# Expert tiles on TensorE: weights addressed in place by a register instead of through a ring of copies

**Profile.** How to read it: one execution, slowest core, us unless ns; L and a number is a source line. 1 busy time by engine, 2 the same in 40 slices (tenths; PEclk the granted TensorE clock), 3 DMA queues, 4 the chain that set the end, 5 groups by cost and what they waited for, 6 DMA issues and landing times.

```text
span 590.1 us, 12830 instructions
## 1 busy us (share of the span) xinstructions
PE 393.4 (67%) x4002; PEld 312.8 (53%) x4002; DVE 406.8 (69%) x1043; ACT 256.6 (43%) x612; POOL 264.5 (45%) x277
## 2 busy tenths in 40 slices
PE   6692573168776998777869819718899788983000
PEld 2372462135445887666757607517777677872000
DVE  4468787868886887676778698656777477778321
ACT  2276166143442666455535415315665456651000
POOL 6000047777730000277307777767730077502773
PEclk9856556569998999999995555559999799996555
DMA  9953013214443998799951123125987579963322
GB/s 245 408 214 90 2 63 103 86 45 135 139 117 121 292 296 283 229 302 297 294 163 46 56 88 132 55 80 197 309 296 252 200 239 296 312 234 92 96 71 62
DMA packets 108292, 103.79 MB, mean 176 GB/s; under 512 B 10256, under 2 KB 88160, under 8 KB 108256
## 3 DMA queue, kind: packets, MB, share of 16 engines
q1 hardware_dynamic: 42336, 58.17, 28.9%
q10 hardware_dynamic: 57408, 28.32, 16.2%
q0 software_dynamic: 8512, 16.85, 9.5%
HBM read 34.53 MB, written 32.51 MB: 114 GB/s over the span
## 4 chain that ended last, share of the span: by engine, by line
PE 40%; DVE 30%; ACT 8%; issue 8%; DMA 5%; POOL 5%; ACTq 2%; SPq 2%; POOLq 0%; DVEq 0%
POOL records L366 5%; PE ps L654 4%; PE ps L563 4%; PE ps L579 3%; PE ps L565 3%; DVE hidden L1185 3%; PE ps L564 3%; DVE hidden_lo L1198 3%; DMA row_ring<-rows 3%; PE ps L581 2%; PE ps L580 2%; DVE hidden_lo L1196 2%; ACT hidden L795 2%; ACT hidden L791 2%; PE ps L432 2%
## 5 line engine op out<-in xcount | busy, mean ns | idle before, releaser
L353 POOL DMA_INDIRECT rows<-rows_hl,slot_index x128 | 131.2, 1025 | 110.8 <-DVE slot_index L1093 72.4
L366 POOL DMA_INDIRECT records<-expert_out,slot_index x96 | 92.1, 959 | 118.8 <-DMA expert_out<-y_rows 90.4
L579 PE MATMUL ps<-record_ring,hidden_hi 128*128 128x128 f16 x432 | 81.9, 222 | 26.9 <-DVE hidden_lo L1198 18.5
L563 PE MATMUL ps<-xt,record_ring 128*128 128x256 f16 x312 | 86.5, 277 | 9.9 <-ACT xt L784 8.6
L564 PE MATMUL ps<-xt,record_ring 128*128 128x256 f16 x312 | 86.4, 277 | 0.0
L565 PE MATMUL ps<-xt,record_ring 128*128 128x256 f16 x312 | 86.3, 277 | 0.0
L784 ACT COPY xt<-ps 128x512 f16<-128x512 f16 x108 | 62.8, 586 | 46.3 <-PE ps L542 21.8
L581 PE MATMUL ps<-record_ring,hidden_lo 128*128 128x128 f16 x432 | 81.4, 221 | 0.0
L580 PE MATMUL ps<-record_ring,hidden_hi 128*128 128x128 f16 x432 | 81.3, 221 | 0.0
L366 POOL DMA_INDIRECT xT<-expert_out,slot_index x32 | 30.9, 965 | 87.5 <-DMA expert_out<-y_rows 78.0
L1185 DVE SCALAR_TENSOR_TENSOR hidden<-ps,record_ring,hidden 128x256 f32<-128x256 f32 x96 | 42.0, 480 | 39.9 <-ACT hidden L795 39.8
(11 more groups left out here) (216 smaller groups left out, 992.6 us busy)
## 6 DMA issues: line engine op xcount, KB each, us to landing
record_ring<-records SPq DMA_DIRECT2D x48, 418.0 KB
record_ring<-records SPq DMA_DIRECT2D x60, 256.0 KB, 2.9
row_ring<-rows ACTq DMA_DIRECT2D x54, 256.0 KB, 3.4
expert_out<-y_rows ACTq DMA_DIRECT2D x54, 256.0 KB, 2.5
rows<-cond_w SPq DMA_DIRECT2D x2, 3840.0 KB, 17.6
record_ring<-in_L_ffn_w SPq DMA_DIRECT2D x28, 128.0 KB, 2.6
x_rows<-in_x SPq DMA_DIRECT2D x8, 256.0 KB, 4.9
rows<-rows_hl,slot_index POOLq DMA_INDIRECT x128
```

The costliest lines, as they stand in the source:

```text
L353: nc.gpsimd.indirect_dma_start(rows_d[g], bass.IndirectOffsetOnAxis(ap=idx[:, l, k, b:b + 1], axis=0), hl[:, b, :], None).then_inc(s_scat[ ...
L366: nc.gpsimd.indirect_dma_start(gathered(l, b)[:, k, :], None, y_d[g], bass.IndirectOffsetOnAxis(ap=idx[:, l, k, b:b + 1], axis=0)).then_in ...
L563: pe.matmul(o, wh, xt[:, b, 0, :], start=True, stop=False, skip_group_check=True)
L579: pe.matmul(o, hh4[:, slot, f:f + P], w2h, start=(c == 0), stop=False, skip_group_check=True)
```

**Timings so far.**

| | before |
|---|---|
| median of three runs | 589.9 us |
| span of the profiled execution | 590.1 us |
| TensorE matmul busy | 393.4 us (67%) |
| VectorE busy | 406.8 us (69%) |
| ScalarE busy | 256.6 us (43%) |
| GpSimd busy | 264.5 us (45%) |
| queue q1 (holds the record copies) | 58.17 MB, 28.9% of 16 engines |
| record copies | 60 of 256 KB, 48 of 418 KB |

**Reference program.**

```python
# layer 0, after the attention pooling of x: h (4096 tokens x 128)
gates = softmax(xf @ router_w); top_v, top_i = top_k(gates, 2)      # normalised over the two
routed[e] = silu((xf * rsqrt(mean(xf**2) + eps) * rms_w[e]) @ w1[e]) @ w2[e]      # 14 experts
x = x + sum_e masked[:, e] * routed[e] + shared
# layer 1, after x @ W[cat_ids] + b[cat_ids]
g = xf @ gate_w[e] + gate_b[e]; u = xf @ up_w[e] + up_b[e]          # 8 experts
y[e] = (silu(g) * u) @ down_w[e] + down_b[e]
x = x + sum_e probs[:, e] * y[e]                                     # top 2 of 8
```

**Change tried.** SyncE no longer copies records. TensorE reads the expert of the tile from `te` into a register, once for tile_D and once for tile_U, and both address the resident record `rec` by that register. The biases of layer 1 (8 values per partition) are still copied for each tile, into a new ring `bring` of four slots, and ScalarE instead of TensorE waits for that copy. Weight values, matmul shapes and their order are the same.

```diff
--- before.py
+++ after.py
@@ -128,6 +128,7 @@
         wc = sb("cond_w", [P, B, 2 * D], F16)
         rowr = sb("row_ring", [P, RRING, HALVES, 2 * D], F16)
         xt = sb("xt", [P, 2, 2, SLOTS], F16)
+        bring = sb("bias_ring", [P, WRING, DB_AT - BIAS_AT], F16)
         hf = sb("hidden32", [P, 2, 4 * SLOTS])
         hh = sb("hidden_hi", [P, 2, 4 * SLOTS], F16)
         hlo = sb("hidden_lo", [P, 2, 4 * SLOTS], F16)
@@ -280,35 +281,32 @@
                     sp.dma_start(raw1[:, e % 2, 3 * F + j * D:3 * F + j * D + D],
                                  cW[bass.ds(c, 1), :, :].rearrange("a p d -> (a p) d")).then_inc(s_raw1[e % 2], 16)
 
-            def records(l, g):
-
-                rec, nrec, s = (rec0, REC0, L[0]) if l == 0 else (rec1, REC1, L[1])
-                base, tm = g * TM[l], TM[l]
-
-                def load_record(i, j):
+            def biases(g):
+
+                base, tm = g * TM[1], TM[1]
+
+                def load_bias(i, j):
 
                     off = WRING * i if type(i) is not int else 0
                     slot = (base + j) % WRING
-                    e = sp.value_load(te[0:1, l, g, bass.ds(j + off, 1)], min_val=0, max_val=NEXP[l] - 1)
-                    sp.wait_ge(s["D"], base + j + 1 + off)
-                    sp.dma_start(wr[:, slot, 0:nrec].bitcast(I32),
-                                 rec[:, bass.ds(e, 1), :].rearrange("p a c -> p (a c)").bitcast(I32)).then_inc(
-                                     s["w"][slot], 16)
-                sp.wait_ge(s_idx[l], g + 1)
+                    e = sp.value_load(te[0:1, 1, g, bass.ds(j + off, 1)], min_val=0, max_val=E1 - 1)
+                    sp.wait_ge(L[1]["h"], base + j + 1 + off)
+                    sp.dma_start(bring[:, slot, :].bitcast(I32),
+                                 rec1[:, bass.ds(e, 1), BIAS_AT:DB_AT].rearrange("p a c -> p (a c)").bitcast(I32)).then_inc(
+                                     L[1]["w"][slot], 16)
+                sp.wait_ge(s_idx[1], g + 1)
                 loops = tm // WRING
                 with sp.Fori(0, loops) as turn:
                     for j in range(WRING):
-                        load_record(turn, j)
+                        load_bias(turn, j)
                 for j in range(WRING * loops, tm):
-                    load_record(0, j)
+                    load_bias(0, j)
 
             sp.wait_ge(s_rec1, E1)
             sp.wait_ge(s_dbrow, 32)
             sp.wait_ge(s_credit, 1)
             for g in range(G):
-                records(0, g)
-            for g in range(G):
-                records(1, g)
+                biases(g)
             for q in range(NQ):
                 sp.wait_ge(s_x1, B + QB * (q + 1))
                 sp.dma_start(out[QB * q:QB * q + QB].rearrange("b p d -> p b d"),
@@ -550,22 +548,21 @@
             def n_turn(n):
                 return n[1]
 
-            def tile_U(l, n, slot, b):
+            def tile_U(l, n, b, w):
                 s = L[l]
                 pe.wait_ge(s["xt"], val(n) + 1 + CREDIT)
-                pe.wait_ge(s["w"][slot], 16 * (n_turn(n) + 1))
                 pe.wait_ge(s["silu" if l == 0 else "h"], val(n) + 3)
                 for m in range(1 + l):
                     for c in range(FC):
                         o = bank(2 + 2 * b + m)[:, c * SLOTS:(c + 1) * SLOTS]
                         at = 2 * F * m + c * P
-                        wh, wl = wr[:, slot, at:at + P], wr[:, slot, at + F:at + F + P]
+                        wh, wl = w[:, at:at + P], w[:, at + F:at + F + P]
                         pe.matmul(o, wh, xt[:, b, 0, :], start=True, stop=False, skip_group_check=True)
                         pe.matmul(o, wh, xt[:, b, 1, :], start=False, stop=False, skip_group_check=True)
                         mm = pe.matmul(o, wl, xt[:, b, 0, :], start=False, stop=True, skip_group_check=True)
                 mm.then_inc(s["U"], 1)
 
-            def tile_D(l, n, slot, b):
+            def tile_D(l, n, slot, b, w):
                 s = L[l]
                 pe.wait_ge(s["lo"], val(n) + 1 + CREDIT)
                 pe.wait_ge(s["y"], val(n) + 3)
@@ -574,19 +571,29 @@
                     o = bank(6 + b)[:, h * D:h * D + D]
                     for c in range(FC):
                         at = at0 + 2 * D * c
-                        w2h, w2l = wr[:, slot, at:at + D], wr[:, slot, at + D:at + 2 * D]
+                        w2h, w2l = w[:, at:at + D], w[:, at + D:at + 2 * D]
                         f = c * SLOTS + h * P
                         pe.matmul(o, hh4[:, slot, f:f + P], w2h, start=(c == 0), stop=False, skip_group_check=True)
                         pe.matmul(o, hh4[:, slot, f:f + P], w2l, start=False, stop=False, skip_group_check=True)
                         mm = pe.matmul(o, hlo4[:, slot, f:f + P], w2h, start=False,
                                        stop=(c == FC - 1 and l == 0), skip_group_check=True)
                     if l == 1:
-                        mm = pe.matmul(o, ones16[:, :], wr[:, slot, DB_AT:DB_AT + D], start=False, stop=True,
+                        mm = pe.matmul(o, ones16[:, :], w[:, DB_AT:DB_AT + D], start=False, stop=True,
                                        skip_group_check=True)
                 mm.then_inc(s["D"], 1)
 
             def tiles(l, g):
                 base, tm = g * TM[l], TM[l]
+                pe.wait_ge(s_idx[l], g + 1)
+                if l == 1 and g == 0:
+                    pe.wait_ge(s_rec1, E1)
+                    pe.wait_ge(s_dbrow, 32)
+                rec = rec0 if l == 0 else rec1
+
+                def weights(i):
+
+                    e = pe.value_load(te[0:1, l, g, bass.ds(i, 1)], min_val=0, max_val=NEXP[l] - 1)
+                    return rec[:, bass.ds(e, 1), :].rearrange("p a c -> p (a c)")
 
                 def num(i):
                     return (base + i, (base + i) // WRING), (base + i) % WRING, (base + i) % 2
@@ -597,10 +604,10 @@
                         tile_T(l, n, slot, b)
                     if i >= 2:
                         n, slot, b = num(i - 2)
-                        tile_D(l, n, slot, b)
+                        tile_D(l, n, slot, b, weights(i - 2))
                     if 0 <= i < tm:
                         n, slot, b = num(i)
-                        tile_U(l, n, slot, b)
+                        tile_U(l, n, b, weights(i))
                 for i in range(-1, 2):
                     step(i)
                 loops = (tm - 3) // WRING
@@ -610,8 +617,9 @@
                             k = base + 2 + j + d
                             return (WRING * turn + k, turn + k // WRING), k % WRING, k % 2
                         tile_T(l, *at(1))
-                        tile_D(l, *at(-2))
-                        tile_U(l, *at(0))
+                        tile_D(l, *at(-2), weights(WRING * turn + j))
+                        n, _, b = at(0)
+                        tile_U(l, n, b, weights(WRING * turn + 2 + j))
                 for i in range(2 + loops * WRING, tm + 2):
                     step(i)
 
@@ -784,9 +792,11 @@
                     nc.scalar.copy(xt[:, b, :, :].rearrange("p k s -> p (k s)"),
                                    bank16(b)[:, 0:2 * SLOTS]).then_inc(s["xt"], 1)
 
-                def silu(n, b, slot):
+                def silu(n, b, slot, filled):
                     act.wait_ge(s["U"], n + 1 + CREDIT)
                     act.wait_ge(s["lo"], n + 3)
+                    if l == 1:
+                        act.wait_ge(s["w"][slot], 16 * (filled + 1))
                     if l == 0:
                         nc.scalar.activation(hf[:, b, 0:FC * SLOTS], bank(2 + 2 * b), ACT.Silu,
                                              scale=INV).then_inc(s["silu"], 1)
@@ -840,7 +850,7 @@
                     if ok(-2) and l == 1:
                         y_copy(n + off, n, turn)
                     if ok(0):
-                        silu(n + 2 + off, n % 2, (n + 2) % WRING)
+                        silu(n + 2 + off, n % 2, (n + 2) % WRING, (n + 2) // WRING + turn)
                     if ok(1) and (n + 3) % 2 == 1:
                         if loop or i0 + 4 < tm:
                             load_rows(g, i0 + 4, turn)
@@ -861,7 +871,7 @@
                     step(i, 0)
 
             def bias_of(slot, k):
-                return wr[:, slot, BIAS_AT + 2 * k:BIAS_AT + 2 * k + 2].bitcast(F32)
+                return bring[:, slot, 2 * k:2 * k + 2].bitcast(F32)
 
             for g in range(G):
                 tiles(0, g)
@@ -1181,7 +1191,7 @@
                     if l == 1:
                         for c in range(FC):
                             f = slice(c * SLOTS, (c + 1) * SLOTS)
-                            ub_ = wr[:, slot, BIAS_AT + 2 * (FC + c):BIAS_AT + 2 * (FC + c) + 2].bitcast(F32)
+                            ub_ = bring[:, slot, 2 * (FC + c):2 * (FC + c) + 2].bitcast(F32)
                             ins = v.scalar_tensor_tensor(hf[:, b, f], bank(3 + 2 * b)[:, f], ub_,
```

**Predicted.** TensorE was taken to bind; two loads, register addresses and 0.2 us for the rest made its queue a floor of 2.9 and 3.4 us per tile, adding 60 x 0.9 + 48 x 0.8 = 92 us: 682 us, range 605 to 780.

**Outcome.** Run time went up by 20.3%.

| | before | after |
|---|---|---|
| median | 590.7 us (587.35 to 592.15) | 709.9 us (708.23 to 711.36) |
| ratio | | 1.203, 95% interval 1.198 to 1.208 |
| span of the profiled execution | 590.1 us | 707.3 us |
| TensorE matmul busy | 393.4 us (67%) | 435.7 us (62%) |
| VectorE busy | 406.8 us | 407.4 us |

The change costs 119 us. The copies are gone, 36 MB of them, and VectorE and ScalarE are as busy as before. TensorE's busy time is 42 us longer with as many matmuls (4,002) of nearly the same median length, as their records overlap less when they come further apart. The loss lies in the two tile stretches. The first transpose to the last tile_D matmul of layer 0 took 120.8 us before and takes 190.7 us now; the first to the last tile_D matmul of layer 1 took 135.0 us and takes 183.1 us. That is 69.9 + 48.1 = 118.0 us.

What follows compares the result with a forecast made beforehand.

Steps and rivals of the forecast that it cites:

- TensorE binds, and the copies are off its path: Both tile stretches: TensorE, busy 0.84 and 0.87, never waits for a record copy; dropping 108 copies frees almost nothing on the path.
- own case for the other side: Addresses free, loads hidden under queued matmuls, freed DMA time shortens waits for xt and rows: about 583 us; faster by over 1%: 0.12.
- A load holds the queue for 0.75 us: TensorE's queue: each register load with its arithmetic takes about 0.75 us, as on SyncE; two make 1.5 us per tile.
- One address for each of 18 or 26 matmuls, 66 ns each: Every weight-reading matmul gets a register address at SyncE's 66 ns: 1.2 us per tile in layer 0, 1.7 in layer 1.
- The queue runs ahead, so it is a floor and not a sum: TensorE's queue work overlaps the array, setting a floor per tile: 2.9 us against 2.0 in layer 0, 3.4 against 2.7 in layer 1.
- 92 us forecast: Added time over both layers' tiles: 60 x 0.9 + 48 x 0.8 = 92 us, nothing given back.
- the 0.2 us per tile: TensorE's queue: the rest, beside loads and addresses, takes about 0.2 us per tile in each layer.
- its own floors: Layer 1: queue floor of 3.4 us per tile against 2.7 before, entered in the sum as 48 x 0.8.
- The fall of the clock: If gaps on TensorE also let the granted clock fall to half, as between the stretches, the cost is 190 us.

**Why the prediction was right in direction and range, and which terms were off.**

The forecast was 682 us in a range of 605 to 780, with slower at 0.80; the change took 590.7 to 709.9 us.

**Main cause, shown.** The change put two register loads and 8 (layer 0) or 13 (layer 1) address computations per tile on TensorE's own instruction queue, which handles them one after the other, and this queue became the longest chain of both tile stretches. In the loops its records take 3.2 us per tile in layer 0 and 3.9 us in layer 1 and follow each other with hardly a pause (gaps of over 0.2 us make 2.2 of 189 us and 6.2 of 181), where the kernel before took 1.9 and 2.7 us per tile. With neither loads nor computed addresses the kernel took 580.2 us, with the addresses alone 592.2, with the loads alone 618.6, with both 709.9. With the loads doubled it took 842.4 us, with one load per tile instead of two 650.3 us: 0.61 and 0.55 us for each load.

**"TensorE binds, and the copies are off its path": the first half right, the second wrong by 9.3 us.** The forecast read from the profile that TensorE never waits for a record copy, and gave nothing back for dropping them. In layer 1 that holds: TensorE's waits there (405 to 535 us) are on VectorE, but for 0.7 us.

```profile
PE ps L579 <- DVE hidden_lo L1198: 16.0, 25, 1.5
```

In layer 0 it does not. The profile names ScalarE's copy xt for 7.6 us of waits (186 to 300 us), but it names one semaphore where the queue waited for several. The trace's semaphore events show that before eight tiles of layer 0 xt had been done for 1.6 to 3.1 us when the record copy landed, and TensorE went on only then: 7.3 us of idle time in all. The kernel without copies and with nothing new on TensorE took 580.2 us, 9.3 us less than before; in it the first to the last tile_D matmul of layer 0 took 108.2 us instead of 116.9, and the waits named xt fell to 1.2 us. The forecast's own case for the other side, with loads and addresses at nothing, had put such a kernel at about 583 us.

**"A load holds the queue for 0.75 us": nearly right.** It was read from SyncE's queue. On TensorE's queue a load takes 0.64 us, or 0.75 us where the place of the expert is computed first, and the two of a tile hold it for 1.57 us on average in the loops; the runs with more and with fewer loads price one at 0.61 and 0.55 us. The load's own record is 0.30 us of that, and its bounds check with the gaps around it about as much again. The Trainium skill, DMA: Bandwidth & Descriptors, section Latency and other measured facts, gives about 600 ns as the floor of such a load. The runs' price agrees; the record alone is shorter.

**"One address for each of 18 or 26 matmuls, 66 ns each": both factors wrong, and the product right by luck.** There is one address for each distinct weight slice, 8 and 13 per tile. But each needs more: its record is 46 ns, and from one to the next, with the matmuls handed over between, 0.12 to 0.17 us pass. So the forecast's 1.2 and 1.7 us per tile stood against 1.04 and 1.69 us measured, as the two errors cancelled.

**"The queue runs ahead, so it is a floor and not a sum": right, and the step that carried the forecast.** The four kernels with and without loads and addresses show it: the loads alone cost 38.4 us and the addresses alone 12.0 us, both together 129.7. Most of the 38.4 us came in layer 0, where the loads alone already fill the queue. The Trainium skill, Advanced Engine Details and Errata, section Sequencer and Instruction Queues, says that an engine instruction is pushed into a queue for engine instructions, while a control instruction starts executing in the sequencer's microcode. The trace agrees that the two overlap: in one step tile_D's matmuls ran until 238.78 us while the next load had been at work since 238.315.

**The size: 92 us forecast, 119 measured.** The step that was mis-sized is the 0.2 us per tile for all that the queue does besides loads and addresses. These are us per tile on TensorE's queue, averaged over the turns of the loops, each record with the gap behind it:

| | forecast, layer 0 | measured | forecast, layer 1 | measured |
|---|---|---|---|---|
| two loads | 1.5 | 1.57 | 1.5 | 1.57 |
| addresses | 1.2 | 1.04 | 1.7 | 1.69 |
| waits, counters, loop branch | 0.2 | 0.60 | 0.2 | 0.60 |
| sum | 2.9 | 3.21 | 3.4 | 3.86 |

The branch alone is a record of about 208 ns in most turns of four tiles. The loads' 1.57 us contains one in each turn that takes 0.70 us instead of 0.30. Three things kept the miss smaller than this: the sum took 0.8 us for layer 1 where its own floors, 3.4 less 2.7, give 0.7; the copies' 9.3 us came back; and the 20 tiles outside the loops cost less than those inside, 0.6 us each against 1.2. From the last tile_U of one group to the first of the next it takes 5.8 us against 5.2 before in layer 0, and 7.5 against 7.7 in layer 1. The fall of the clock that was priced at 190 us did not come: it stayed at 1.00 and 0.98.

**What to carry to other kernels.**

Before you replace a copy by a register address, count the queue instructions that the engine gets for it, and set their sum per tile beside the engine's time per tile: a queue with slack takes them for little, and once it is full nearly every one is paid in full. Count its waits and loop branches in that sum too: here they were 0.6 us per tile. A load of 0.6 us belongs on an engine whose queue is idle, as SyncE's was. If the address must be on the busy engine, load once per tile and keep the register; here that took back half of the loss (709.9 to 650.3 us) and left the copies the better choice. Where a wait names another engine but that engine was done before the wait ended, look at the queue's own records: records without a pause between them mean that the queue is late, and a long wait record that ends with a transfer's landing means that the transfer was late. Both cases stood here under the same name, xt: the first in the kernel with one load per tile, the second in the kernel before.

**What the runs showed of the hardware that was not expected.**

- A TENSOR_LOAD of four bytes took 302 ns in the median and up to 847 ns; of the 93 recorded in the layer 1 stretch 14 took more than 400 ns. In the loops of the changed kernel a load of 0.61 to 0.79 us comes back at the same place of every turn, about 8 us after the branch in layer 0 and 9.5 us in layer 1. What sets the longer ones was not looked for.
- With four loads per tile the granted clock fell to 0.58 in layer 0 and to 0.86 in layer 1, while with two it stayed at 1.00 and 0.98. The time shows nothing of this fall, as the queue was the bound.
- A matmul whose weights are at a register's address is as long as one at a constant address (273 ns in the median), and one computed address serves all matmuls that share it (1,104 addresses for 2,328 matmuls).
